# Attention over five times: mixing differences of values in place of values

**Trace summary.** How to read it: one execution, slowest core, us unless ns; L and a number is a source line. 1 busy time by engine, 2 the same in 40 slices (tenths; PEclk the granted TensorE clock), 3 DMA queues, 4 the chain that set the end, 5 groups by cost and what they waited for, 6 DMA issues and landing times.

```text
span 257.3 us, 4443 instructions
## 1 busy us (share of the span) xinstructions
PE 239.9 (93%) x1788; PEld 143.0 (56%) x1788; DVE 117.5 (46%) x334; ACT 74.8 (29%) x145; POOL 14.4 (6%) x26
## 2 busy tenths in 40 slices
PE   6999999997989899999999999799999999999992
PEld 2478476654555545546464667475665445444461
DVE  5300519687993422212022284426919644444442
ACT  4313344172001641120204543038223222222220
POOL 4000000000830000000001000200000000000000
PEclk9999999999999999999999999797999999999998
DMA  5999999980043809679999999500000000000002
GB/s 164 413 416 425 419 421 421 416 336 10 0 163 124 367 3 363 292 281 418 382 423 423 428 425 420 237 0 3 0 0 0 3 0 1 3 0 3 0 0 51
DMA packets 8086, 53.09 MB, mean 206 GB/s; under 512 B 1181, under 2 KB 1629, under 8 KB 3076
## 3 DMA queue, kind: packets, MB, share of 16 engines
q1 hardware_dynamic: 7908, 52.70, 51.0%
q10 hardware_dynamic: 160, 0.13, 0.2%
HBM read 52.50 MB, written 0.33 MB: 205 GB/s over the span
## 4 chain that ended last, share of the span: by engine, by line
PE 77%; DVE 13%; ACT 3%; issue 3%; DMA 1%; POOL 1%; DVEq 0%
PE bank L1012 73%; DVE ring L682 2%; DVE arena L777 2%; DVE arena L763 2%; PE bank L1467 2%; DVE ring L763 2%; DMA arena<-in_windows 1%; DVE arena L845 1%; PE bank L1322 1%; POOL arena L359 1%; ACT arena L432 1%; PE bank L1384 1%; DVE arena L593 1%; ACT L415 0%; ACT L456 0%
## 5 line engine op out<-in xcount | busy, mean ns | idle before, releaser
L1012 PE MATMUL bank<-mean_w 128*128 128x512 bf16 x137 | 36.1, 407 | 1.7 <-POOL mean_w L340 1.0
L1012 PE MATMUL bank<-w_exp,x_slot 128*64 (+1 forms) x136 | 32.5, 594 | 0.0
L1012 PE MATMUL bank<-ring,arena 128*32 128x256 f32 (+1 forms) x336 | 29.4, 452 | 1.6 <-DVE arena L845 1.3
L1012 PEld LDWEIGHTS bank<-mean_w 128*128 128x128 bf16 x137 | 13.9, 104 | 18.9 <-issue 6.9
L1012 PEld LDWEIGHTS bank<-w_exp,x_slot 128*64 128x64 f32 x136 | 10.3, 137 | 17.0 <-issue 16.1
L1012 PEld LDWEIGHTS bank<-ring,arena 128*32 128x32 f32 x336 | 13.2, 109 | 11.0 <-issue 8.4
L1012 PE MATMUL bank<-w_exp,arena 128*64 (+1 forms) x136 | 17.5, 385 | 0.5
L845 DVE COPY arena<-bank 128x512 f32<-128x512 f32 x8 | 5.2, 686 | 24.0 <-PE bank L1322 24.0
L950 DVE TENSOR_TENSOR arena<-bank,arena 128x512 f32<-128x512 f32 (+1 forms) x9 | 6.2, 689 | 19.6 <-PE bank L1012 19.6
L410 ACT ACTIVATE squares<-normed 128x640 f32<-128x640 f32 x4 | 2.9, 736 | 41.3 <-DVE normed L639 41.3
L1012 PE MATMUL bank<-normed,w_qkv 128*128 128x320 f32 x48 | 14.5, 444 | 0.0
(11 more groups left out here) (216 smaller groups left out, 370.9 us busy)
## 6 DMA issues: line engine op xcount, KB each, us to landing
ring<-in_w_exp SPq DMA_DIRECT2D x24, 1024.0 KB, 18.0
w_exp<-in_w_exp SPq DMA_DIRECT2D x8, 1536.0 KB, 18.6
ring<-in_w_exp SPq DMA_DIRECT2D x8, 512.0 KB, 9.1
extra<-in_w_exp SPq DMA_DIRECT2D x2, 1024.0 KB, 8.0
ring<-in_w_conv SPq DMA_DIRECT2D x1, 1920.0 KB, 8.7
w_qkv<-in_w_qkv SPq DMA_DIRECT2D x1, 1536.0 KB, 11.9
w_proj<-in_w_proj SPq DMA_DIRECT2D x1, 1024.0 KB, 14.0
extra_up<-in_w_exp SPq DMA_DIRECT2D x1, 1024.0 KB, 5.0
```

What stands on the lines that cost most here:

```text
L1012: return nc.tensor.matmul(o, w, x, start=start, stop=stop, **kw)
```

**Old kernel.**

| | us |
|---|---|
| time, median of 3 runs | 257.4 (255.13 to 257.99) |
| profiled execution, its own time | 259.12 |
| its span | 257.3 |
| PE busy | 239.9 (93%) |
| DVE busy | 117.5 (46%) |
| ACT busy | 74.8 (29%) |
| POOL busy | 14.4 (6%) |
| mean granted clock of TensorE | 0.983 |

**Reference program.**

```python
qkv = x @ W_attn.T                      # layer 0: 4 query sets, one k, one v
for g in range(N_QUERY_SETS):
    att = jnp.einsum('bhqd,bhkd->bhqk', q, k) * scale
    att = jnp.where(causal, att, -jnp.inf)
    att = jax.nn.softmax(att, axis=-1)
    y = jnp.einsum('bhqk,bhkd->bhqd', att, v)
    outs.append(y.transpose(0, 2, 1, 3).reshape(Bz, Tz, C))
return jnp.concatenate(outs, axis=-1) @ W_proj.T
h = h + _L0_attn_ref(_layernorm(h, axis=-1), ...)   # then experts, then the same with layer 1
```

**Patch.** Since the probabilities of one query sum to one, the mix of values is the query's own value plus the sum, over d = 1 to 4, of probability times (earlier value less own value). The pairs of d = 0 are left out of the spread, the products and the adds. The own value goes through the projection by itself, once for all sets, with the four sets' weights summed by GpSimd (`w_proj_sum`). VectorE computes the four differences, and ScalarE's copies `vx` go. In the first layer the two halves' score products get a buffer each (ring slots 7 and 5), the score matmuls of both halves run one behind the other after projection tiles 7 to 9, the values' tiles come after them, `lane_to` moves to another place and is written during the convolutions, and the order of the expert loads follows. The values are scaled after the softmax shift, and the residual product moves from there to behind the differences. `keep_warm` before the probabilities goes from 30 to 3 and 4 in the first layer, and from 18 to 3 and 1 in the second.

```diff
+LATER = PAIRS - T
-WARM = dict(... softmax0=30, softmax1=18, ...
+WARM = dict(... softmax0=3, softmax1=3, prob0=4, prob1=1, ...
...
-        vx = [carve(arena, 4480, 2, PAIRS, B), carve(arena, 1920, 2, PAIRS, B)]
+        v_less = [carve(arena, 4480, 2, LATER, B), carve(arena, 1920, 2, LATER, B)]
+        w_proj_sum = carve(w_sum, 0, 2, D)
-        prods = [[carve(slot(7), SETS * B * OFF[d], SETS, (T - d) * B) for d in range(T)],
+        prods = [[[carve(slot((7, 5)[r]), SETS * B * OFF[d], SETS, (T - d) * B) for d in range(T)] for r in range(2)],
...
             # SyncE
-            for es in ((0, 1, 2, 3), (4, 5)):
-                for part in range(2):
-                    for e in es:
-                        load_exp0(e, part)
-            sp.wait_ge(conv_mm, 11)
-            load_exp0(6, 0)
-            load_exp0(6, 1)
+            for part in range(2):
+                for e in range(4):
+                    load_exp0(e, part)
+            load_exp0(4, 0)
+            load_exp0(4, 1)
+            sp.wait_ge(score_mm[0], 2 * T)
+            load_exp0(5, 0)
+            load_exp0(5, 1)
             sp.wait_ge(qkv_mm[0], 12)
             load_exp0(8, 0)
             load_exp0(8, 1)
+            load_exp0(9, 0)
             sp.wait_ge(spread_mm[0], 16)
-            load_exp0(9, 0)
+            load_exp0(6, 0)
+            load_exp0(6, 1)
             sp.wait_ge(proj_mm[0], 2)
...
             # GpSimd
-                    for d in range(1, T):
+                    for d in range(2, T):
...
+            for st in range(1, SETS):
+                g.tensor_tensor(w_proj_sum, w_of_set[:, :, 0, :] if st == 1 else w_proj_sum, w_of_set[:, :, st, :], ALU.add)\
+                    .then_inc(w_sum_ready, 1)
...
             # ScalarE: squares_of(0), then attention
+                    act.wait_ge(conv_mm, 11)
+                    act.wait_ge(ld_const, 16)
+                    lanes_to()
...
-                if l == 0:
-                    shifted_values(l)
                 act.wait_ge(shifted_ready[l], T)
...
-                if l == 0:
-                    lanes_to()
-                else:
-                    shifted_values(l)
-                for d in range(T):
+                for d in range(1, T):
...
             # VectorE
-                    if l == 0 and r == 1:
-                        dve.wait_ge(score_mm[l], d + 1)
...
-                if l == 0:
-                    scaled_values()
-                else:
+                if l == 1:
                     dve.wait_ge(lane_rstd_ready, 1)
                     factors()
...
-                if l == 0:
-                    dve.wait_ge(rms_row_mm, 1)
-                    then(v.tensor_tensor(resid_v[:, :, 0:N], turned, bank[7][:, 0:N].unsqueeze(1).to_broadcast([P, 2, N]), ALU.mult))
-                else:
-                    scaled_values()
+                scaled_values()
...
-                for d in range(T):
+                for d in range(1, T):
                     v.tensor_tensor(score[l][:, blk[d]], score[l][:, blk[d]], inv[l][:, late[d]], ALU.mult).then_inc(prob_ready[l], 1)
...
+                def less(d):
+
+                    at = OFF[d] - T
+                    v.tensor_tensor(v_less[l][:, :, at:at + T - d, :].rearrange("p r s b -> p r (s b)"), values[l][:, :, 0:(T - d) * B],
+                                    values[l][:, :, d * B:N], ALU.subtract).then_inc(v_less_ready, 1)
+
+                less(1)
+                dve.wait_ge(prob_hi_ready[l], T - 1)
+                n = LATER * w
+                v.tensor_tensor(prob_lo[:, 0:n], score[l][:, T * w:T * w + n], prob_hi[:, 0:n].bitcast(f32), ALU.subtract)\
+                    .then_inc(prob_lo_ready, 1)
+                for d in range(2, T):
+                    less(d)
+                if l == 0:
+                    dve.wait_ge(rms_row_mm, 1)
+                    then(v.tensor_tensor(resid_v[:, :, 0:N], turned, bank[7][:, 0:N].unsqueeze(1).to_broadcast([P, 2, N]), ALU.mult))
+
+                dve.wait_ge(v_less_ready, (T - 1) * (l + 1))
...
             # TensorE
-                    qkv_tile(7)
-                    scores(0, 0)
-                    qkv_tile(8)
-                    scores(0, 1)
-                    qkv_tile(9)
-                    for d in range(2, T):
-                        scores(0, d)
+                    for i in range(7, 10):
+                        qkv_tile(i)
+                    for r in range(2):
+                        for d in range(T):
+                            scores(r, d)
                     qkv_tile(10)
                     qkv_tile(11)
-                    for d in range(T):
-                        scores(1, d)
...
                 keep_warm(WARM[f"softmax{l}"], 5)
-                pe.wait_ge(prob_hi_ready[l], T)
+                pe.wait_ge(ld_proj, 16)
+                pe.wait_ge(values_ready, 2 * l + 2)
+                if l == 0:
+                    pe.wait_ge(w_sum_ready, SETS - 1)
+                w_all = w_proj_sum if l == 0 else w_proj[:, :, 0, :]
+                for mo in range(2):
+                    for r in range(2):
+                        mm(bank[4 + mo][:, 0:N], w_all[:, r, mo * P:(mo + 1) * P], values[l][:, r, :], r == 0, False, skip_group_check=True)
+                keep_warm(WARM[f"prob{l}"], 3)
+                pe.wait_ge(prob_hi_ready[l], T - 1)
...
-                n = PAIRS * w
+                n = LATER * w
...
-                            x = mm(o, w_proj[:, r, st, mo * P:(mo + 1) * P], y, r == 0 and st == 0, r == 1 and st == sets - 1)
+                            x = mm(o, w_proj[:, r, st, mo * P:(mo + 1) * P], y, False, r == 1 and st == sets - 1, skip_group_check=True)
```

More of the change, by code:

```diff
@@ L46 @@
 RING = 8
-WARM = dict(taps=9, gelu1=7, gelu2=4, rope=13, centred=5, softmax0=30, softmax1=18, resid1=3, centred1=5, onehot=8, place=2,
+WARM = dict(taps=9, gelu1=7, gelu2=4, rope=13, centred=5, softmax0=3, softmax1=3, prob0=4, prob1=1, resid1=3, centred1=5, onehot=8, place=2,
             x_slot=2, resid2=3, centred2=5, resid3=3, centred3=5, rank1=6, pos1=6, unit1=3)
@@ L79, in audio_tower @@
         f32r = mybir.dt.float32r
-        with ExitStack() as first:
-            lane_to = first.enter_context(nc.sbuf_tensor("lane_to", [P, P * HD], f32r))
         extra_up = sb("extra_up", 2 * F0)
@@ L86, in audio_tower @@
         w_gates = sb("w_gates", 2 * (E0 + E1))
+        w_sum = sb("w_sum", 2 * D)
         mean_w = sb("mean_w", P)
@@ L114, in audio_tower @@
         back1_all = sb("back1", BACKS * N, f32r)
+        with ExitStack() as first:
+            lane_to = first.enter_context(nc.sbuf_tensor("lane_to", [P, P * HD], f32r))
         place1 = sb("place1", NT * SLOTS1, f32r)
@@ L211, in audio_tower @@
         rows_cleared, last_rows_cleared = sem("rows_cleared"), sem("last_rows_cleared")
-        lane_rstd_mm = [sem(f"lane_rstd_mm{l}") for l in range(2)]
-        lane_rstd_ready = [sem(f"lane_rstd_ready{l}") for l in range(2)]
-        values_ready = [sem(f"values_ready{l}") for l in range(2)]
+        lane_rstd_mm, lane_rstd_ready = sem("lane_rstd_mm"), sem("lane_rstd_ready")
+        values_ready = sem("values_ready")
         top2_ready, second_ready, mask_ready, count_mm, full_ready, cum_mm, rank1_mm, pos1_ready = (
@@ L227, in audio_tower @@
         pads_set, iotas, lane_ready, slot_ids = sem("pads_set"), sem("iotas"), sem("lane_ready"), sem("slot_ids")
-        prob_hi_ready, prob_lo_ready = ([sem(f"prob_{part}_ready{l}") for l in range(2)] for part in ("hi", "lo"))
+        prob_hi_ready, prob_lo_ready = [sem(f"prob_hi_ready{l}") for l in range(2)], sem("prob_lo_ready")
         conv_mm, conv_out = sem("conv_mm"), sem("conv_out")
@@ L240, in audio_tower @@
         shifted_ready = [sem(f"shifted_ready{l}") for l in range(2)]
-        exp_ready = [sem(f"exp_ready{l}") for l in range(2)]
+        exp_ready = sem("exp_ready")
         prob_ready = [sem(f"prob_ready{l}") for l in range(2)]
-        vx_ready = [sem(f"vx_ready{l}") for l in range(2)]
+        v_less_ready, w_sum_ready = sem("v_less_ready"), sem("w_sum_ready")
         spread_mm = [sem(f"spread_mm{l}") for l in range(2)]
@@ L248, in audio_tower @@
         proj_mm = [sem(f"proj_mm{l}") for l in range(2)]
-        logit_mm = [sem(f"logit_mm{l}") for l in range(2)]
+        logit_mm = sem("logit_mm")
         lsub_ready, lexp_ready = sem("lsub_ready"), sem("lexp_ready")
@@ L356, in attention @@
                     pool.wait_ge(weighted_ready[l], (4, 2)[l] * (part + 1))
-                    for d in range(1, T):
-                        dst = w[:, part * n:(part + 1) * n, d * width:T * width]
-                        g.tensor_tensor(dst, dst, w[:, part * n:(part + 1) * n, OFF[d] * width:(OFF[d] + T - d) * width], ALU.add)\
+                    for d in range(2, T):
+                        at = (OFF[d] - T) * width
+                        dst = w[:, part * n:(part + 1) * n, (d - 1) * width:(T - 1) * width]
```

(77 more changed lines are left out.)

18 lines of the change are left out of this document (8 added, 10 removed).

**Predicted.** The prediction took VectorE to bound both attention stages. Gains of 7.3 us in the first layer and about 3.6 us in the second sum to 10.9 us, giving 246.5 us, range 243 to 251.

**After the run.** The edit saved 3.3% of the run time.

The changed kernel takes 247.59 us (median of 4 runs, 247.26 to 249.53) beside 256.27 us for the kernel before in the same series (4 runs, 255.13 to 257.99). The ratio is 0.9672, with a 95% interval of 0.9587 to 0.9757: 8.7 us (3.3%) faster, with 6.2 to 10.6 us inside the interval.

The account below looks back on a forecast made before the run.

Parts of the forecast that it names:

- The mechanism: Both attention stages: VectorE sets the time through softmax, products and sums, with TensorE waiting at most steps.
- the five terms of the sum: Gains forecast: first layer's product start 2.5 us, products 2.6, adds 1.9, last projection 0.3; second layer 3.6.
- The start of the products with values: First layer, score stage and softmax: products with values start earlier by a net 2.5 us.
- the idle 2.45 us ahead of the second score products: First layer: projection tiles first let ScalarE's copy finish before VectorE comes free, taking off 2.4 us.
- Softmax was to lose another 1.9 us: First layer: value scaling and ScalarE's copies no longer precede exp, and one of five blocks goes; about 1.9 us.
- the 1.8 us that I set against it: First layer, behind the probabilities: cost of the moved residual product, 0.81 us, and the differences, about 1.0 us.
- The products with the values: First layer: sixteen products go from 480 columns at about 0.57 us to 320 at about 0.41; 2.6 us.
- The adds: First layer: VectorE's add runs of 3.77 and 2.07 us lose their longest step; about 1.9 us.
- The end of the first attention: First layer: the last projection matmuls are a fifth shorter; 0.3 us.
- The second layer: Second attention: spread and products end about 2 us earlier, GpSimd's adds save 0.8, the projection 0.8; about 3.6 us.
- fall into TensorE's softmax wait: Attention: the four new own-value matmuls per output fit into time TensorE waits during softmax.
- The clock, the strongest way to be slower: Softmax through routing: fewer warm-ups halve the clock, doubling some 14 us of TensorE work; about 260 us; chance of slower 0.03.

**Why the prediction came out as it did.**

The forecast was 246.5 us with a range of 243 to 251, from a gain of 10.9 us; the measured time is 247.59 us beside 256.27 us for the kernel before. The mechanism was right, save that TensorE and no longer VectorE ends the first attention after the change. The gain was forecast too large, 10.9 us against a measured 8.7 us. That the time is only 1.1 us off is in part luck, since the forecast was set against 257.4 us and the kernel before then came out at 256.27. Against the traces, which differ by 10.1 us from the first attention on, each of the five terms of the sum is right to within 0.6 us; inside the first, three steps are off by 0.6 to 0.8 us and partly cancel.

The main cause of the gain is that ten pairs are mixed in place of fifteen: about 6.3 of these 10.1 us. With everything else of the change kept and the fifteen pairs put back, the kernel took 254.9 us, 0.9884 of the time before in its series, where the whole change has 0.9672. In its trace the residual sum of the first attention came 4.53 us later, and the second attention took 1.79 us longer (1.48 us up to its projection, 0.31 us from there to the next norm, with the projection partly or wholly at 1.2 GHz in both traces). Order and warm-up count give 3.6 us: 2.49 us in the first score stage and 1.09 us from warm-up matmuls that no longer overrun. The last 0.2 us are not assigned.

**The start of the products with values (forecast 2.5 us, measured 1.9).** The step that fell short was that the idle 2.45 us ahead of the second score products (queries times keys for the second half of the channels) would go almost wholly, 2.4 us. 1.64 us went: those products still wait 0.81 us for ScalarE's copy of the last query tile. ScalarE copies no faster than TensorE makes tiles, one about every 1.1 us, and waits 0.64 us for each. With the projection tiles put back between the scores the kernel took 250.53 us, and in its trace 1.65 us came back.

Softmax was to lose another 1.9 us, by value scaling and copies out of its way and by one block of five less. Ahead of exp it lost 0.84 us, the rest of the 2.49, and shorter blocks behind exp gave about 0.5. Exp in the trace of before and of after:

```profile
52.84 2.17 ACT L432 ACTIVATE arena<-arena 128x640 f32<-128x640 f32 x5 [5.35 <-DVE arena L698]
...
55.03 1.28 ACT L456 ACT_TABLE_LOAD   x1
...
56.33 0.60 ACT L456 ACTIVATE arena<-arena 128x480 f32<-128x480 f32 x1
```

```profile
44.19 1.28 ACT L462 ACT_TABLE_LOAD   x1
...
52.21 0.60 ACT L462 ACTIVATE arena<-arena 128x480 f32<-128x480 f32 x1 [6.73 <-DVE arena L729]
```

Before, exp waited about 0.6 us for the table load behind the copies, while VectorE was ready at 55.7 us; after, it waits for VectorE alone. Taking the value scaling of 0.88 us away brought VectorE only about 0.3 us, since it then waits 0.46 us for the score matmuls. No run takes the scaling or the copies away alone, so this split is read from the traces.

What VectorE took over came out cheaper than the 1.8 us that I set against it, at about 1.1 us. The residual product fitted into the 0.83 us for which VectorE had waited for TensorE ahead of the first product: with fifteen pairs and the residual product at its new place, the products start 2.86 us after the first probabilities, as before. The four differences take about 1.6 us and not 1.0, but 0.43 us of them fill a wait for ScalarE; less the 0.5 us of the shorter blocks, the products start 0.61 us later than with fifteen pairs.

**The products with the values (forecast 2.6 us, measured 2.7).** Sixteen products went from 0.575 to 0.41 us each, and VectorE runs them one behind the other in both kernels. That VectorE sets the time of the stage, as the prediction has it, no longer holds after the change. TensorE spreads a block in 0.40 us, and the chain that ended last in the window from 58 to 72 us of the trace after goes through TensorE from the first product on:

```profile
58.92 0.50 DVE ring L773
59.42 0.04 issue
59.46 13.00 PE bank L1023 x60
```

**The adds (forecast 1.9 us, measured 2.4).** The longest add of each of VectorE's two runs, 1.19 and 0.70 us, is the forecast 1.9. The second run lost that and no more, 2.07 to 1.34 us. The first run went from 3.77 to 2.14 us, since its add of 384 columns also fell, from 1.25 to 0.81 us. In the kernel before, that add took 1.25 us while GpSimd was adding and 0.57 us while it stood still. From the chain of before, and GpSimd's adds before and after:

```profile
69.36 1.19 DVE arena L777
...
70.57 1.25 DVE arena L777
...
76.25 0.02 issue
76.27 0.57 DVE arena L777
```

```profile
64.89 8.09 POOL L359 TENSOR_TENSOR ring<-ring 128x512 f32<-128x512 f32 x8 [61.29 <-DVE ring L763]
```

```profile
60.75 5.06 POOL L365 TENSOR_TENSOR ring<-ring 128x384 f32<-128x384 f32 x6 [39.15 <-DVE ring L773]
```

The Trainium skill, page "SBUF — State Buffer", section "SBUF: two separate sides", says that a VectorE operation with two SBUF inputs and a GpSimd operation that reads SBUF exclude each other for a whole instruction; the trace of before agrees in direction, and shows the delay as 0.1 to 0.7 us for each add. GpSimd is adding through nearly all of VectorE's first run in both kernels, so why the 384-column add was held up 0.4 us less after the change stays open.

**The end of the first attention (forecast 0.3 us, measured 0.1).** The shorter projection hardly shows, as the end has changed hands. In the changed kernel VectorE's adds end at 69.05 us, and TensorE, which runs without a gap from the spread through both halves of the projection, releases the residual sum at 70.98 us. Before, TensorE waited for the last add.

**The second layer (forecast 3.6 us, measured 3.0).** Fewer warm-ups gave 1.09 us: the kernel before with 11 in place of 18 there, 254.45 us, starts its products with values that much earlier in the layer. The shorter blocks and one add less gave another 1.5 us up to the projection. That the own-value matmuls (the own value's way through the projection) fall into TensorE's softmax wait was right for the first layer (they end at 55.5 us, the high parts of the probabilities at 56.5) and not quite for the second, where they and one warm-up start the spread 0.2 us after the high parts end (147.29 against 147.09 us). The projection shrank by 0.44 us and not by 0.8. A fifth of 4.01 us would be 0.8 us, but the lower clock caught more of it in the trace after: before, the first four of its eight instructions went at 0.28 us each and the last four at 0.53; after, all eight went at about 0.4 us, where the same shape took 0.23 us in the first layer (3.62 us for 16).

**The clock, the strongest way to be slower.** I gave about 260 us for the case that fewer warm-ups halve the clock from softmax to routing. It did not come true. In the changed kernel the granted clock is 1.00 from the scores to the end of the first attention. Where it did fall, in the kernel with the projection tiles between the scores, after 2.52 us without a matmul and to 0.61 and 0.54 for four microseconds, nothing came later, since VectorE was the slower of the two there. A second fall in that trace, in the first router (0.55), cost about 1 us; the changed kernel has none there. In the second layer's projection and in the ranking behind its router the clock is low in both profiled executions, with 18 warm-ups and with 4.

**The time against the trace.** The profiled executions differ by 11.8 us, the medians by 8.7, because the trace of before is of an execution 2.9 us above its median and the trace of after is of the fastest of its kernel. Of the 11.8, 1.66 us lie ahead of the change, in the first six matmuls, 4.64 against 2.84 us. The 10.1 us that remain lie within the measured 6.2 to 10.6. Single executions of one kernel differ by up to 3.7 us, and places where TensorE runs slowly are at least part of that: the kernel before with seven warm-ups less once ran free of three that the trace of before has, 5.0 us in sum. How often each of them falls in either kernel was not counted, so whether the change makes them rarer or more frequent, and with it the last 1.4 us between medians and traces, stays open.

**What to carry to other kernels.**

When weights sum to one, the self term can leave the mix: what is left is a sum over differences. Here it took a third off the spread and the products and 2.4 of 5.8 us off VectorE's adds, for four subtractions, partly inside a wait, and one more projection that fits into a wait in the first layer. Price such a change from the engine that sets the pace in each piece, and look again at who ends the stage: here VectorE set the pace before, and TensorE, without a gap, the new end. Before a trace difference is put down to a change, compare the stretch ahead of it; 1.66 us of 11.8 had nothing to do with it here.

**What the runs showed of the hardware that was not expected.**

The profile's granted clock does not show every slow stretch. The first six matmuls of the program took 4.64, 4.81 and 4.40 us in three executions and 2.84 us in two, with the same TensorE instructions ahead of them, and the row of that stretch grants 1.00 in the slowest and in the fastest kind. In before:

```profile
6.00:11.00 5.00, 4.75 (x8) 1.99 (x9) 2.05 (x8) 2.01 (x5) 0.00 (x0) 1.00 0.97 396
```

and in the kernel before with 11 warm-ups:

```profile
6.00:11.00 5.00, 4.65 (x15) 2.25 (x16) 2.04 (x8) 2.78 (x6) 0.00 (x0) 1.00 1.00 421
```

In the same 5 us the second one ran 15 matmul instructions and the first 8. The durations have to be read. The Trainium skill, page "TensorE: Matmul & The Clock Gate", Part 1, says that the number of slow matmuls at the start of one kernel changes from run to run; these traces agree.

The clock also fell after very little idle time. In the changed kernel's second layer TensorE paused for 0.40 us ahead of the projection, behind spreads of 80 columns, and the stretch of 4.5 us that holds the projection had a granted clock of 0.62. In the kernel before, with 18 and with 11 warm-ups, 1.52 and 1.53 us of idle time stood at the same place; the clock fell to 0.57 with the first and stayed at 1.00 with the second. How long TensorE stood still just before does not tell these executions apart.
